# The accumulating scatter of a mixture-of-experts stage: per-block waits replaced by counts of landings per expert

**Profiler page.** How to read it: one execution, slowest core, us unless ns; L and a number is a source line. 1 busy time by engine, 2 the same in 40 slices (tenths; PEclk the granted TensorE clock), 3 DMA queues, 4 the chain that set the end, 5 groups by cost and what they waited for, 6 DMA issues and landing times.

```text
span 482.4 us, 6381 instructions
## 1 busy us (share of the span) xinstructions
PE 340.8 (71%) x1788; PEld 272.0 (56%) x1789; DVE 281.2 (58%) x883; ACT 124.1 (26%) x254; POOL 121.9 (25%) x145
## 2 busy tenths in 40 slices
PE   0969696839894796975647450846489988888870
PEld 0757463628683674754535350533189977777750
DVE  3077558777797857878848762035036555554540
ACT  1012117400680104911028200110033432323200
POOL 7020022011302083110540126003303333233232
PEclk9987595958995598975759656575889999999986
DMA  8799941000790020031100002001223333433322
GB/s 278 273 332 335 336 144 47 1 1 1 320 422 31 2 46 6 2 113 38 29 23 0 4 24 52 0 12 29 49 56 60 63 55 56 66 48 62 44 24 31
DMA packets 29266, 42.38 MB, mean 88 GB/s; under 512 B 5965, under 2 KB 26490, under 8 KB 28602
## 3 DMA queue, kind: packets, MB, share of 16 engines
q1 hardware_dynamic: 20038, 33.84, 21.2%
q0 software_dynamic: 7968, 5.92, 8.8%
q10 hardware_dynamic: 1236, 2.33, 1.4%
HBM read 22.17 MB, written 19.86 MB: 87 GB/s over the span
## 4 chain that ended last, share of the span: by engine, by line
PE 31%; DVE 25%; DMA 24%; issue 8%; POOL 7%; ACT 2%; POOLq 1%; ACTq 0%; SPq 0%; DVEq 0%
DMA out_rows<-front,yrow 20%; POOL dispatched L471 6%; PE psA L548 5%; PE psA L584 5%; DVE vmax L1167 4%; PE psB L699 2%; DMA dispatched<-xs,slotu 2%; PE psB L707 2%; DMA mw<-in_posr 2%; PE psB L731 2%; PE psB L537 2%; PE psB L653 1%; DVE v L1177 1%; DVE lnst L1007 1%; PE psB L631 1%
## 5 line engine op out<-in xcount | busy, mean ns | idle before, releaser
L486 POOL DMA_INDIRECT out_rows<-front,yrow x26 | 40.8, 1570 | 94.8 <-DMA out_rows<-front,yrow 69.9
L784 PE MATMUL psA<-mw,hpad 128*128 x208 | 52.7, 398 | 13.4 <-DVE hpad L1336 13.3
L775 PEld LDWEIGHTS psB<-xT,v 128*128 128x128 f32 x416 | 51.6, 196 | 2.8 <-ACT xT L953 1.6
L775 PE MATMUL psB<-xT,v 128*128 128x128 f32 x416 | 52.1, 280 | 0.9 <-ACT xT L953 0.9
L784 PEld LDWEIGHTS psA<-mw,hpad 128*128 128x128 f32 x208 | 38.4, 194 | 22.1 <-issue 17.6
L471 POOL DMA_INDIRECT dispatched<-xs,slotu x24 | 33.0, 1377 | 51.2 <-DVE slotu L1282 45.1
L548 PE MATMUL psA<-tokw,front 128*111 128x256 f32 (+1 forms) x144 | 33.9, 397 | 11.8 <-DMA mw<-in_posr 11.8
L548 PEld LDWEIGHTS psA<-tokw,front 128*111 128x111 f32 (+1 forms) x144 | 25.2, 176 | 19.3 <-issue 11.4
L1336 DVE TENSOR_SCALAR hpad<-psB,mb 128x128 f32<-128x128 f32 x104 | 29.3, 344 | 5.5 <-PE psB L775 4.6
L949 ACT ACTIVATE v<-mw 128x1024 f32 x26 | 27.5, 1057 | 18.3 <-issue 18.3
L423 POOL TENSOR_SCALAR lnv<-lnmv 111x3 f32<-111x3 f32 x16 | 3.8, 239 | 110.5 <-DVE lnmv L1010 110.4
(11 more groups left out here) (230 smaller groups left out, 677.7 us busy)
## 6 DMA issues: line engine op xcount, KB each, us to landing
dispatched<-padrow SPq DMA_DIRECT2D x5, 2470.0 KB, 21.4
mw<-in_mw SPq DMA_DIRECT2D x2, 4096.0 KB, 18.2
front<-in_pat SPq DMA_DIRECT2D x4, 888.0 KB, 5.0
front<-dispatched SPq DMA_DIRECT2D x26, 130.0 KB, 2.1
mw<-in_w1f SPq DMA_DIRECT2D x1, 1024.0 KB, 9.3
mw<-in_w2f SPq DMA_DIRECT2D x1, 1024.0 KB, 10.5
front<-in_mb SPq DMA_DIRECT2D x1, 1024.0 KB, 5.5
out_rows<-hall SPq DMA_DIRECT2D x4, 222.0 KB
```

The lines of the kernel that those rows point to most:

```text
L486: p.indirect_dma_start(out=out, out_offset=bass.IndirectOffsetOnAxis(ap=yrow[:, q:q + 1], axis=0), in_=yb[:, j, :], in_offset=None, comput ...
L775: ins = mm(psB[:, j, f * 128:(f + 1) * 128], w1s[:, j, c, f * 128:(f + 1) * 128], xbT[:, j, c, :], start=(c == 0), stop=(c == DC - 1))
L784: ins = mm(psA[:, 2 + j, 0:D], hTe[:, j, f, :], mw2[:, bass.ds(e, 1), f, :], start=(f == 0), stop=(f == FFC - 1))
```

**Starting point.**

| what | value |
|---|---|
| time, median of 3 | 484.61 us (483.04 to 484.62) |
| profiled execution | 484.19 us, span 482.4 us |
| busy share PE / PEld / DVE / ACT / POOL | 71 / 56 / 58 / 26 / 25% |
| chain that ended last: DMA `out_rows<-front,yrow` | 20% of the span |
| `L486 POOL DMA_INDIRECT` x26 | 40.8 us busy, 94.8 us idle before |
| `L1345 DVE TENSOR_TENSOR` (fills `yb`) x26 | 11.0 us busy, 23.3 us idle before |

**Task.**

```python
logits = xf @ Wr + br
topk_w, topk_idx = jax.lax.top_k(logits, 2)
topk_w = softmax(topk_w)
gate = sum(one_hot(topk_idx, 8) * topk_w[..., None], axis=1)
h = relu(einsum('th,ehf->etf', xf, W1) + b1)      # 256 -> 512
y = einsum('etf,efh->eth', h, W2) + b2            # 512 -> 256
out = residual + einsum('te,eth->th', gate, y)
```

**Modification.** Counts instead of the preceding block.

For each block, VectorE works out how many blocks of preceding experts lie on even and on odd numbers (8 more small instructions after the plan). GpSimd reads two of these counts into registers ahead of each scatter and waits for that many landings on either semaphore, 16 at the least, in place of the landing of the block before. So that blocks without that wait never meet on a spare row, `out` gets 26 x 128 spare rows in place of 128, all zeroed by one transfer (3328 rows of 1 KB), and the rows of an idle block are moved by 128 times its number.

```diff
-            sp.dma_start(out[B * S:, :], padrow[:, 0:D]).then_inc(residual, 16)
+            sp.dma_start(out[B * S:, :].rearrange("(n p) d -> p n d", p=128),
+                         padrow[:, 0:D].unsqueeze(1).to_broadcast([128, NBLK, D])).then_inc(residual, 16)
...
+            pool.wait_ge(turns, TURNS)
             def store(b, q):
                 j = q % 2
+                landed = [pool.value_load(bturn[0:1, n, b:b + 1], min_val=16, max_val=16 * (NBLK // 2))
+                          for n in range(min(b, 2))]
                 need(pool, "ys", b)
                 need(pool, "yrows", b)
-                if b:
-                    pool.wait_ge(y_stored[1 - j], ((b - 1) // 2 + 1) * 16)
+                for n in range(min(b, 2)):
+                    pool.wait_ge(y_stored[n], landed[n])
...
+            d.tensor_tensor(bw[:, 3], bw[:, 2], blkno[:], ALU.mult)
+            turn_step(d.tensor_tensor(bw[:, 4], bw[:, 2], nblk[:, 3, :].unsqueeze(1).to_broadcast([128, NBLK, E]), ALU.mult))
+            turn_step(d.tensor_reduce(bres[:, 2:4], bw[:, 3:5], AX, ALU.add))
+            d.scalar_tensor_tensor(yoff[:], bres[:, 2, :], -128.0, own[:], ALU.mult, ALU.add)
+            turn_step(d.tensor_scalar(turn[:, 1], bres[0:1, 3], 0.5, -0.25, ALU.mult, ALU.add))
+            turn_step(d.tensor_scalar(turn[:, 1], turn[:, 1], MAGIC, -MAGIC, ALU.add, ALU.add))
+            turn_step(d.tensor_tensor(turn[:, 0], bres[0:1, 3], turn[:, 1], ALU.subtract))
+            turn_step(d.tensor_scalar(bturn[:], turn[:, 0:2], 16.0, 16.0, ALU.mult, ALU.max))
...
-                d.tensor_copy(yrow[:, q:q + 1], xb[:, q, D:D + 1])
+                d.tensor_scalar(yrow[:, q:q + 1], xb[:, q, D:D + 1], yoff[:, bass.ds(b, 1)], None, ALU.add)
```

More of the change, by code:

```diff
@@ L209, in vit_tower @@
         idle = sb("idle", [128, NBLK])
+        own = sb("own", [128, NBLK])
+        yoff = sb("yoff", [128, NBLK])
+        turn = sb("turn", [1, 2, NBLK])
+        bturn = sb("bturn", [1, 2, NBLK], I32)
         blkno = sb("blkno", [128, NBLK, E])
         eno = sb("eno", [128, NBLK, E])
-        bw = yc[:].rearrange("p j t -> p (j t)")[:, 0:3 * NBLK * E].rearrange("p (j b e) -> p j b e", b=NBLK, e=E)
-        bres = sb("bres", [128, 2, NBLK])
+        bw = yc[:].rearrange("p j t -> p (j t)")[:, 0:5 * NBLK * E].rearrange("p (j b e) -> p j b e", b=NBLK, e=E)
+        bres = sb("bres", [128, 4, NBLK])
         gate2 = sb("gate2", [128, XBUF, 2])
@@ L244, in vit_tower @@
         sg = {k: Signal(sem(k), n) for k, n in (per | per_block).items()}
-        dispatched, pads, plan = (sem(n) for n in ("dispatched", "pads", "plan"))
+        dispatched, pads, plan, turns = (sem(n) for n in ("dispatched", "pads", "plan", "turns"))
         x_loaded = [sem(f"x_loaded{n}") for n in range(XBUF)]
@@ L283, in vit_tower @@
         PLAN = 10
+        TURNS = 6
         TERNARY = 6
@@ L380, in _ @@
             p.iota(idle[:], pattern=[[128, NBLK]], base=DUMMY - 128 * LEAST, channel_multiplier=0, allow_small_or_imprecise_dtypes=True)
+            p.iota(own[:], pattern=[[128, NBLK]], base=0, channel_multiplier=0, allow_small_or_imprecise_dtypes=True)
             p.iota(eno[:], pattern=[[0, NBLK], [1, E]], base=0, channel_multiplier=0, allow_small_or_imprecise_dtypes=True)
@@ L1311, in _ @@
             step(d.tensor_tensor(bw[:, 1], bw[:, 2], nblk[:, 4, :].unsqueeze(1).to_broadcast([128, NBLK, E]), ALU.mult))
-            step(d.tensor_reduce(bres[:], bw[:, 0:2], AX, ALU.add))
+            step(d.tensor_reduce(bres[:, 0:2], bw[:, 0:2], AX, ALU.add))
             d.tensor_copy(bint[0:1, 0], bres[0:1, 0])
@@ L1315, in _, with turn_step @@
             assert steps[0] == PLAN
+            turned = [0]
+            def turn_step(ins):
+                ins.then_inc(turns, 1)
+                turned[0] += 1
+                dve.wait_ge(turns, turned[0])
+            d.tensor_tensor(bw[:, 3], bw[:, 2], blkno[:], ALU.mult)
[6 more added lines that the diff above has]
+            turn_step(d.tensor_scalar(bturn[:], turn[:, 0:2], 16.0, 16.0, ALU.mult, ALU.max))
+            assert turned[0] == TURNS
             def result_rows(b, q):
@@ L1410 @@
            for k, v in arrays.items()}
-    out = nc.dram_tensor("out_rows", (B * S + 128, D), F32, kind="ExternalOutput").ap()
+    out = nc.dram_tensor("out_rows", (B * S + NBLK * 128, D), F32, kind="ExternalOutput").ap()
     vit_tower(nc, aps, out)
```

**Estimate beforehand.** The prediction took the last stage to be paced by scatters waiting for landings, with TensorE's 3.73 us a block as the new floor. It summed 115.8 - 96.3 - 1.5 = 18 us saved, forecasting 467 us, range 461.5 to 474 us.

**Outcome.** Change in run time: -4.7%.

The changed kernel took 460.41 us (459.35 to 461.43) against 483.83 us for the kernel before (medians of four; the 484.61 us of the table is the median of its first three): a ratio of 0.9529, 95% interval 0.9475 to 0.9584.

The account below looks back on a forecast made before the run.

Parts of the forecast that it names:

- The main cause: Last stage: scatters waiting for landings set its pace, not an engine, with 25 steps of 4.63 us each.
- The floor: Last stage without the landing wait: down-projections 3.73 us apart, TensorE busy throughout, 93 us for 115.8 us.
- 3.85 us a block: Scatters of the last stage: 3.85 us taken for each block, 96.3 us in sum.
- 1.5 us of lag at the end: End of the last stage: 1.5 us, subtracted from the saving besides the 96.3 us for the blocks.
- 3.3 us for a scatter without a landing to wait for: GpSimd, blocks after an expert's first: 1.58 us instruction, 0.75 us to start it, 1 us for two register reads.
- The rival: GpSimd's register reads in the last stage take 1.2 us each: 4.73 us a block, about 488 us; chance of slower 0.04.
- The additions: VectorE's counts, during the first block's loading, cost at most a microsecond; the larger clearing transfer is issued far ahead of the scatters.

**Why the prediction was right in the mechanism and wrong in the size.**

**The main cause.** Before, the last stage was a chain of 26 scatters (the indirect DMAs that add a block's results into `out`), each started about 0.75 us after the landing of the one before and landing 3.8 us later: 4.63 us a block. The change cut that chain, and TensorE's 3.73 us of work per block became the pace. Shown by putting back the old wait alone in the changed kernel, with all its other parts: 482.28 us, scatters 4.60 us apart again, against 460.41 us. This part of the prediction held.

**The floor held.** The prediction read the new pace off the first blocks of the old trace, before scatters had backed up: down-projections 3.73 us apart. In the new trace they are 3.73 to 3.83 us apart from the first block to the 24th, 86.1 us for 23 steps.

**The terms that were mis-sized.** The forecast was 467 us, 461.5 to 474 us. For the scatters it took 3.85 us a block, 96.3 us, and 1.5 us of lag at the end: 97.8 us. Measured were 91.7 us from the first scatter to the last, 6.1 us less. The step behind both terms was that GpSimd needs 3.3 us for a scatter without a landing to wait for: 1.58 us of instruction, 0.75 us to start it and 1 us for two register reads, one after the other. That would have averaged 3.7 us a block with the longer step at each expert's first block, even with TensorE, and delays would have stayed. The shortest step in the new trace is 1.92 us. The size of the reads was right, 0.57 us each on average; what failed is the addition. GpSimd's sequencer goes on to the next block's reads while the scatter instruction is still running, and the 1.92 us are that instruction (1.61 us) and a gap of 0.30 us. The trace of the kernel before held this gap already, between the indirect DMAs that fill `dispatched` and wait for nothing; 0.75 us is the start after a landing, and after VectorE's last instruction on the rows a scatter starts in 0.28 us:

```profile
341.55 1.36 POOL L471 DMA_INDIRECT dispatched<-xs,slotu  x1 [0.30 <-issue]
```

With 1.92 us the average is (4.6 + 2 x 1.92)/3 = 2.8 us, well under 3.73, and a delay is soon made up: an expert's first step and the one behind it take 6.3 to 7.7 us together, two of TensorE's 7.46 us. In a kernel without any order wait or read (it leaves out adding the experts' results to the token rows) the 25 steps took 91.03 us: all that remained cost 0.7 us in the profiles, where the prediction had charged 4.5 us (25 x 0.12 + 1.5). That is 3.8 of the 6.1 us; the other 2.2 us lie in the floor, 25 x 3.73 = 93.25 us for 91.03 us.

The Trainium skill, Perfetto Trace Analysis, section "DMA Instruction — SWDGE (GPSIMD)", states that the sequencer hands such an instruction on and is then ready for the next, while the descriptors are still to be written. The trace agrees: with four more reads per scatter, reads began within 0.4 us of a scatter whose instruction runs 1.54 us.

**The last two blocks.** TensorE's last two steps are shorter (3.51 and 2.64 us), since no up-projection follows any more. The floor of 25 x 3.73 us had counted them in full, 1.3 us too much. In the kernel without order they are 3.52 and 2.22 us, 1.7 of the floor's 2.2 us.

**The rival.** The way to a slower kernel, register reads of 1.2 us each that set GpSimd's pace (about 488 us), was the right thing to watch and wrong in price: with six reads in place of two a step between blocks of one expert became 4.0 us and the kernel 474.86 us, 14.5 us slower. Two reads fit under the scatter's own instruction of 1.54 us; six, 3.37 us, don't.

**The additions.** The prediction gave the counts at most 1 us and the larger clearing nothing. In the changed kernel with the old wait put back, counts, clearing and spare rows together show no cost (0.9978, 0.9953 to 1.0004). The counts are done at 340.2 us, and VectorE's first block row starts at 351.3 us.

**What to carry to other kernels.**

Where a wait chains one DMA's landing to the next one's start, the stage's first steps, before the chain has backed up, can show the pace of the next engine in line; here 3.73 us was read and 3.73 to 3.83 us measured. More buffers didn't help this chain (the kernel before with four result buffers in place of two: 484.28 us); fewer ordered pairs did. When adding up an engine's step, ask which parts run on its sequencer and which behind it, and add only those that truly follow each other.

**What the runs showed of the hardware.**

A register read on GpSimd takes 0.54 us (0.57 us as the mean of four) and overlaps the indirect DMA instruction before it: two per scatter, with what was left of the order, cost 0.7 us over 25 steps, and four more made the kernel 14.5 us slower (474.86 for 460.41 us).

Two scatters that overlap land no later: in the changed kernel 14 of the 25 start less than 3.8 us after the one before, and landings take 3.5/3.8/4.3 us (shortest, median, longest; 3.7 us for the one that follows after 1.92 us), 3.7/3.8/4.3 us in the same kernel with the old wait.

The start of the stage differs between profiles, and the change's parts don't explain it. TensorE stands idle for over 7 us ahead of the first block and comes back at a granted clock of 0.50, the lower of its two levels. In the windows of the kernel before and of the changed kernel (stretch, us, busy us and instructions of each engine, PEclk, DMA share, GB/s):

```profile
354.00:356.00 2.00, 1.53 (x13) 1.29 (x12) 0.82 (x4) 0.82 (x2) 0.00 (x0) 0.99 0.16 53
```

```profile
354.00:356.00 2.00, 2.00 (x11) 1.90 (x10) 0.00 (x0) 0.00 (x0) 0.00 (x0) 0.50 0.27 67
```

The clock came back later in the second profile, and the first up-projection took 3.78 us for 3.32 us, where later ones take 1.95 us at full clock. The changed kernel with the old wait put back had its first scatter at 360.49 us with all additions, earlier than the kernel before (361.21 us); the kernel before with four result buffers had it at 362.61 us with none of them, and the clock was 0.50 there too in 354 to 356 us. So the later start of the changed kernel's profile (362.97 us) is not the price of the additions. The Trainium skill, TensorE: Matmul & The Clock Gate, Part 1: The HAM clock gate, gives the idle level as 1.2 GHz, 4 of 8 clock pulses; the granted clock of 0.50 agrees.
